# Layer 1's feed-forward-to-projection stretch as one program, with token tiles between context tiles

## The edit

The five programs become one, `middle()`. All engines walk through one list of events. W events turn, cut and keep layer 1's key and value weights (2 x 8 slabs); K, V and B make the keys and values of a context tile and turn its keys; A, S, T and F take a token tile through a norm, scaling, turning and the feed-forward product; G and P turn a slab of query weights and make queries or new keys with features along the rows, for 4 and for 3 token tiles. The feed-forward part scales each row by its own largest value instead of all rows by one. Layer 0's program stores its turned, cut context tiles to DRAM (1 MB each) and `middle()` reads them from there; that program also issues the loads of the first three and of the key and value weights at its end.

```diff
-        scratch[L] = (dram(f"qT{n}_d", (L.kvh, L.d, G, TOKENS)),
-                      (dram(f"kT{n}_d", (L.kvh * L.d, BATCH * CTX) if L.normed else (L.units, L.d, CTX)), dram(f"kl{n}_d", (L.kvh, L.d, TOKENS))),
+        scratch[L] = (dram(f"qT{n}_d", (L.kvh, L.d, G, TOKENS) if L.normed else (L.kvh, G, L.d, TOKENS)),
+                      (dram(f"kT{n}_d", (L.kvh * L.d, BATCH * CTX)), dram(f"kl{n}_d", (L.kvh, L.d, TOKENS))),
                       (dram(f"v{n}_d", (BATCH * CTX, L.kvh * L.d)), dram(f"vl{n}_d", (TOKENS, L.kvh * L.d))),
...
-                            if i >= NX:
-                                t = i - NX
-                                sp.wait_ge(x_lo, 2 * i + 2)
-                                sp.dma_start(xT_d[t], f32(xt[:, i % 2, :, :, :])).then_inc(xt_stored[i % 2], 16)
+                            sp.wait_ge(x_lo, 2 * i + 2)
+                            sp.dma_start(xT_d[i], f32(xt[:, i % 2, :, :, :])).then_inc(xt_stored[i % 2], 16)
...
                     store_q(NQ * TT - 1)
                     finish(more)
+                    for c, w in enumerate((wk1, wv1)):
+                        sp.dma_start(w1_raw[:, c], w.rearrange("(m p) k -> p m k", p=P)).then_inc(w1_loaded[c], 16)
+                    for i in range(3):
+                        sp.dma_start(f32(xc[:, i, :, :, :]), xT_d[i]).then_inc(xc_loaded[i], 16)
...
-                        if i >= NX + 2:
-                            act.wait_ge(xt_stored[p], 16 * len([t for t in range(i - NX) if (NX + t) % 2 == p]))
+                            act.wait_ge(xt_stored[p], 16 * (i // 2))
...
-                                 qT_d[g, :, :, b * QLEN:(b + 1) * QLEN]).then_inc(qk_loaded[p], 16)
+                                 (qT_d[g] if L.normed else qT_d[g].rearrange("h d s -> d h s"))[:, :, b * QLEN:(b + 1) * QLEN]).then_inc(qk_loaded[p], 16)
...
+        def middle():
+
+            L, D, CW = L1, L1.d, L1.cw
+            NX = (BATCH * CTX + P - 1) // P
+            FS = CW // P
+            NF = HID * 3 // 2 // P
...
+            pb = [ps(st, f"mid_pb{i}", [P, BANK]) for i in range(8)]
+            kb, vb, bb, fb, tb = pb[0], pb[1], pb[2], pb[3:5], pb[5:7]
+            ob = [pb[0], pb[2], pb[3], pb[4]]
...
+            def events():
+
+                for k in range(KS):
+                    yield ("W", k)
+                yield ("K", 0)
+                for k in range(KS):
+                    yield ("W", KS + k)
+                yield ("V", 0)
+                yield ("A", 0)
+                yield ("B", 0)
+                ahead = {1: [("A", 1), ("WM", 0), ("WM", 1), ("WM", 2), ("WM", 3)],
+                         2: [("WM", 4), ("WM", 5), ("WM", 6), ("WM", 7), ("WS", 0)],
+                         3: [("WC", 0), ("WC", 1), ("WC", 2)],
+                         4: [("WC", 3), ("WC", 4), ("WC", 5), ("S", 0)],
+                         5: [("WC", 6), ("WC", 7), ("S", 1), ("T", 0)],
+                         6: [("T", 1)]}
+                for i in range(1, 7):
+                    yield ("K", i)
+                    yield from ahead[i]
+                    yield ("V", i)
+                    yield ("B", i)
+                for t in range(TT):
+                    yield ("F", t, 0)
+                    if t + 2 < TT:
+                        yield ("A", t + 2)
+                    yield ("F", t, 1)
+                    yield ("K", 7 + t)
+                    if t + 2 < TT:
+                        yield ("S", t + 2)
+                    elif t == TT - 1:
+                        yield ("A", TT)
+                    yield ("V", 7 + t)
+                    yield ("B", 7 + t)
+                    if t + 2 < TT:
+                        yield ("T", t + 2)
+                for t in range(TT):
+                    yield ("K", 14 + t)
+                    yield ("T", TT + t)
+                    yield ("V", 14 + t)
+                    if t + 1 < TT:
+                        yield ("A", TT + t + 1)
+                    yield ("B", 14 + t)
+                for i in range(21, NX):
+                    yield from tile(i)
+                yield ("G", 0)
+                yield ("G", 1)
+                for f in range(FS):
+                    yield ("P", f, 0)
+                    yield ("P", f, 1)
+                for t in range(TT):
+                    yield ("V", NX + t)
+                    if t == 0:
+                        yield ("G", 2)
+                    elif t == 2:
+                        yield ("G", 3)
+                for f in range(NF):
+                    yield ("P", FS + f, 0)
+                    yield ("P", FS + f, 1)
+                    if f + 4 < NF:
+                        yield ("G", f + 4)
+
+            order = list(events())
...
+                    def turn_w(s):
+                        c, k = s // KS, s % KS
+                        if k == 0:
+                            pe.wait_ge(w1_loaded[c], 16)
+                        if s >= 2:
+                            pe.wait_ge(w_lo, s - 1)
+                        for m in range(FS):
+                            last = pe.transpose(tb[s % 2][:, m * P:(m + 1) * P], w1_raw[:, c, m, k * P:(k + 1) * P], ident[:])
+                        last.then_inc(w_turned, 1)
+
+                    def keys(i):
+                        r, p = rows(i), i % 3
+                        pe.wait_ge(xc_loaded[p], 16 * (i // 3) + 16)
+                        if i:
+                            pe.wait_ge(k_out, i)
+                        for k in range(KS):
+                            if i == 0:
+                                pe.wait_ge(w_lo, k + 1)
+                            last = product(pe, kb[0:r, 0:CW], xc[:, p, 0, k, 0:r], xc[:, p, 1, k, 0:r],
+                                           w1[:, 0, 0, k, :], w1[:, 0, 1, k, :], k == 0, k == KS - 1)
+                        last.then_inc(k_done, 1)
...
+                    def columns(f, g):
+                        n = 2 * f + g
+                        if n == 0:
+                            pe.wait_ge(t_lo, 4 * TT)
+                            pe.wait_ge(k_out, NX)
+                            pe.wait_ge(b_out, NX)
+                            pe.wait_ge(f_added, 2 * TT)
+                        if n >= 4:
+                            pe.wait_ge(p_out, n - 3)
+                        if f < FS:
+                            s_hi, s_lo = (w1[:, 0, a, :, f * P:(f + 1) * P] for a in range(2))
+                        else:
+                            pe.wait_ge(q_lo, 2 * (f - FS) + 2)
+                            s_hi, s_lo = (wq[(f - FS) % 4][:, a] for a in range(2))
+                        for k in range(KS):
+                            last = product(pe, ob[n % 4][:, 0:width(g)].rearrange("p (t n) -> p t n", n=P), s_hi[:, k, :], s_lo[:, k, :],
+                                           xl[:, group(g), 0, k, :], xl[:, group(g), 1, k, :], k == 0, k == KS - 1)
+                        last.then_inc(p_done, 1)
...
+                            if i + 3 < NX:
+                                sp.wait_ge(v_done, i + 1)
+                                sp.dma_start(f32(xc[:, (i + 3) % 3, :, :, :]), xT_d[i + 3]).then_inc(xc_loaded[(i + 3) % 3], 16)
...
+                @block.gpsimd
+                def _(pool):
+                    pool.wait_ge(wf_most, 1)
+                    pool.partition_all_reduce(most[:], most[:], P, bass.bass_isa.ReduceOp.max).then_inc(wf_reduced, 1)
+                    for k in range(KS):
+                        pool.wait_ge(wf_hi_s, k + 1)
+                        pool.tensor_tensor(wf_lo[:, k, :], wf[:, k, :], f32(wf_hi[:, k, :]), ALU.subtract).then_inc(wf_lo_s, 1)
...
+                        elif e[0] == "WC":
+                            k = e[1]
+                            if k == 0:
+                                act.wait_ge(wf_chain, 4)
+                                scale_w(0)
+                            if k + 1 < KS:
+                                scale_w(k + 1)
+                            high_w(k)
...
+                    def spread(t):
+                        p = t % 2
+                        dve.wait_ge(l_done, t + 1)
+                        dve.tensor_reduce(top[:, t:t + 1], xn[:, p, :], AX.X, ALU.max, apply_absolute_value=True).then_inc(topped, 1)
+                        dve.wait_ge(topped, t + 1)
+                        dve.tensor_scalar(top[:, t:t + 1], top[:, t:t + 1], 1e-12, None, ALU.max).then_inc(floored, 1)
+                        dve.wait_ge(floored, t + 1)
+                        dve.reciprocal(scl[:, t:t + 1], top[:, t:t + 1]).then_inc(flipped, 1)
+                        dve.wait_ge(flipped, t + 1)
+                        dve.tensor_scalar(scl[:, t:t + 1], scl[:, t:t + 1], LIMIT, None, ALU.mult).then_inc(ranged, 1)
+                        dve.wait_ge(wf_chain, 6)
+                        dve.tensor_tensor(fac[:, t:t + 1], top[:, t:t + 1], back[:], ALU.mult).then_inc(factored, 1)
+                        dve.wait_ge(scaled, t + 1)
```

(231 more changed lines are left out.)

596 lines of the change are left out of this document (312 added, 284 removed).

## The computation

```python
x = x + tanh(g_xattn[0]) * L0_xattn(layernorm(x), ctx)
# from here ...
x_scale = 448 / max(max(abs(xn)), EPS)          # xn = layernorm(x)
w_scale = 448 / max(max(abs(weight)), EPS)
x = x + tanh(g_ffn[0]) * (clip(xn * x_scale) @ clip(weight * w_scale)) / (x_scale * w_scale)
xn = layernorm(x)
hidden = concatenate([ctx, xn], axis=1)
q = xn @ Wq.T        # 1024 -> 16 heads of 96
k = hidden @ Wk.T    # 1024 -> 4 heads of 96, for 3000 context rows and 896 tokens
v = hidden @ Wv.T
# ... to here is the changed stretch
x = x + tanh(g_xattn[1]) * attention(q, k, v) @ Wo.T
x = x + tanh(g_ffn[1]) * L1_ffn(layernorm(x))
```

## The kernel as it stood

| | before |
|---|---|
| time, median of 3 runs | 2929.01 us (2927.01 to 2930.03) |
| time of the profiled execution | 2927.43 us |
| span of the profiled execution | 2925.7 us |
| TensorE (PE) busy | 2799.5 us, 96% |
| VectorE (DVE) busy | 1175.9 us, 40% |
| ScalarE (ACT) busy | 1129.0 us, 39% |
| GpSimd (POOL) busy | 666.9 us, 23% |
| matmuls and transposes on TensorE | 14380 |
| bytes moved by DMA | 267.31 MB, mean 91 GB/s |

### Profiler output for the unedited kernel

The page is one execution under the profiler, slowest core; times in us unless marked ns, Lnnn a source line. Parts: engine busy times, 40 slices in busy tenths (PEclk is TensorE's granted clock), DMA queues, the critical chain, the costliest instruction groups (busy, mean ns, idle before and its releaser), DMA issues. The chain is left out here.

```text
span 2925.7 us, 38922 instructions
## 1 busy us (share of the span) xinstructions
PE 2799.5 (96%) x14380; PEld 2392.9 (82%) x14380; DVE 1175.9 (40%) x2196; ACT 1129.0 (39%) x2549; POOL 666.9 (23%) x619
## 2 busy tenths in 40 slices
PE   8999999999999998999999999697998999899997
PEld 6888888788788877888888888476998999688884
DVE  3112111222333336665656565544111111777755
ACT  4222222222333347555545554343322222655533
POOL 3000000000111107556555554030000000544420
PEclk9999999999999998999999999798998999899998
DMA  5122222222533326333333332101341232433312
GB/s 180 65 65 71 66 66 67 76 107 102 195 97 101 91 74 198 114 109 107 105 101 108 108 105 61 58 1 56 98 124 42 90 95 79 119 91 86 83 28 66
DMA packets 306181, 267.31 MB, mean 91 GB/s; under 512 B 132594, under 2 KB 263018, under 8 KB 304210
## 3 DMA queue, kind: packets, MB, share of 16 engines
q1 hardware_dynamic: 304914, 262.83, 29.4%
q10 hardware_dynamic: 1088, 2.10, 0.2%
HBM read 189.61 MB, written 75.25 MB: 91 GB/s over the span
## 5 line engine op out<-in xcount | busy, mean ns | idle before, releaser
L45 PE MATMUL pb<-p_w,p_xt 128*128 128x512 f32 (+1 forms) x992 | 397.3, 401 | 2.7 <-DVE p_w L1289 2.3
L47 PE MATMUL pb<-p_w,p_xt 128*128 128x512 f32 (+1 forms) x992 | 388.9, 392 | 0.0
L46 PE MATMUL pb<-p_w,p_xt 128*128 128x512 f32 (+1 forms) x992 | 387.7, 391 | 0.0
L1707 ACT ACTIVATE at_p<-pb,at_nmax 112x487 f32<-112x487 f32 x256 | 171.4, 671 | 327.3 <-DVE at_nmax L1782 327.3
L1073 POOL TENSOR_TENSOR p_w<-p_raw,p_w 128x512 fp32r<-128x512 f32 x48 | 68.5, 1437 | 964.6 <-ACT p_w L1189 964.6
L1297 DVE TENSOR_REDUCE p_inv<-p_sq 128x4 f32<-128x512 f32 (+1 forms) x62 | 42.6, 686 | 472.9 <-ACT p_sq L1196 472.9
L45 PEld LDWEIGHTS pb<-p_w,p_xt 128*128 128x128 f32 (+1 forms) x992 | 185.4, 187 | 43.1 <-DVE p_w L1289 3.1
L47 PEld LDWEIGHTS pb<-p_w,p_xt 128*128 128x128 f32 (+1 forms) x992 | 185.1, 187 | 42.5
L46 PEld LDWEIGHTS pb<-p_w,p_xt 128*128 128x128 f32 (+1 forms) x992 | 185.7, 187 | 38.1
L1552 POOL TENSOR_TENSOR at_k<-at_kr,at_k 128x488 fp32r<-128x488 f32 (+1 forms) x94 | 116.5, 1239 | 366.6 <-DVE at_k L1796 366.6
L45 PE MATMUL pb<-p_w,p_xq 128*128 128x512 f32 x448 | 180.2, 402 | 2.2 <-DMA p_xq<-xT_d 2.2
(11 more groups left out here) (245 smaller groups left out, 6535.5 us busy)
## 6 DMA issues: line engine op xcount, KB each, us to landing
p_raw<-in_L_xattn_Wq_dram SPq DMA_DIRECT2D x32, 512.0 KB, 4.2
at_raw<-in_L_xattn_Wo_dram SPq DMA_DIRECT2D x64, 256.0 KB, 2.8
qT_d<-p_qstage SPq DMA_DIRECT2D x56, 256.0 KB, 2.7
at_qr<-qT_d SPq DMA_DIRECT2D x64, 224.0 KB, 3.1
at_rb<-rT_d SPq DMA_DIRECT2D x64, 224.0 KB, 3.5
at_kr<-kT_d SPq DMA_DIRECT2D x64, 187.5 KB, 2.9
at_vr<-v_d SPq DMA_DIRECT2D x64, 187.5 KB
kv_xin<-in_ctx_dram SPq DMA_DIRECT2D x24, 500.0 KB
```

The costliest lines, as they stand in the source:

```text
L45: pe.matmul(out, stat_hi, mov_hi, start=start, stop=False)
L46: pe.matmul(out, stat_hi, mov_lo, start=False, stop=False)
L47: return pe.matmul(out, stat_lo, mov_hi, start=False, stop=stop)
L1707: act.activation(pr[:, p, h, 0:KVLEN], s[m % 3][0:QLEN, 0:KVLEN], ACT.Exp, bias=nmax[:, p, h:h + 1], accum_out=rsum[:, p, h:h + 1]).then_i ...
```

## Expected

TensorE was taken to bound the kernel, 96% busy over 2925.7 us. Terms 87 + 4 + 41 - 18 - 6 - 4 gave 104 us less, taken as 107: 2822 us, between 2800 and 2852 8 times in 10.

## Timing with the edit

Change in run time: -4.0%.

The kernel after takes 2811.14 us (median of 4, 2810.40 to 2811.97), the kernel before 2929.45 us in the same series. The ratio is 0.9598, 95% interval 0.9581 to 0.9614: 118.3 us less.

A forecast was written before the change was run, and what follows sets the result against it.

The forecast's parts named there:

- held up only at the borders: Layer 0's attention end to layer 1's start, 629 us: TensorE, 96% busy overall, would be delayed only where programs meet.
- 380 transposes fewer, worth 41 us: Context tiles, queries, new keys and weight slabs: 732 transposes become 352, each saving about 0.107 us where TensorE is full.
- Products even but for 4 us: Queries and new keys: 840 products of 384 columns become 360 of 512 and 360 of 384, saving perhaps 4 us.
- 87 us lost in three slow stretches: Program borders: stretches of 52, 43 and 29 us hold about 10, 17 and 10 us of full-clock work.
- 24 us of new costs: Turning first key and value slabs at low clock, 18 us; woven feed-forward waits, slow first products, late weight chain, 6.
- late weight chain: Woven feed-forward tiles: weights ready late, sharing about 6 us with waits and slow first products.
- 63 us net of gaps: Between the two attentions: 87 us of border losses recovered, less new costs of 18 and 6 us.
- Layer 0's stores cost 4 us: Layer 0's projections: 1 MB stored per context tile, mostly hidden, costing 4 us at the crowded start.
- The rival, in which every store holds a tile back by 5 us: Layer 0's projections: late stores delay 24 tiles, 120 us in all, giving 2942 us; slower by over 0.2% given 0.03.
- a second count: Whole change: a count from the ground up gave about 110 us less, against the sum's 104; 107 was taken.

## Review

### Why the prediction came out right in direction and range, and where its sum was off

The main cause of the 118.3 us is the order of the work inside the one program, and next to it stand 380 transposes fewer on TensorE. With nothing but that order undone (all feed-forward tiles, then the second norm, then the context tiles) the kernel took 2883.2 us, 72.7 us of the gain lost. What the order hides is the chain through VectorE, ScalarE and GpSimd that scales and cuts the feed-forward weights, and the norms: bare, they made TensorE wait 63 us, woven 2.7. With the second norm alone put back in one piece the kernel took 2836.1 us, some 25 us more than 2811.1.

The forecast was 2822 us, 107 us less, in a range of 2800 to 2852; measured was 2811.1. Its steps:

- **That TensorE sets the time and is held up only at the borders: right in the main.** Before, TensorE waited 18.6 us for the weights' low parts and 24.6 us in the two norms, at a clock of 0.54 to 0.72. In the kernel after, the part behind the entry runs 482 us at a mean clock of 1.00 with 6 us idle. The name "border" was loose, though: four program ends put back in the undone order cost 6.9 us together, and the chains behind them, bare, cost ten times that.
- **380 transposes fewer, worth 41 us: right.** With 372 of them added to the kernel after, it took 2850.1 us, 39.7 us more, 0.107 us each as the forecast took from the trace.
- **Products even but for 4 us: mis-sized.** Steps of 0.2266 us for 512 columns and 0.1735 for 384 give 840 x 0.1735 = 145.7 us before and 360 x (0.2266 + 0.1735) = 144.0 after: 1.7 us.
- **87 us lost in three slow stretches: right for them, short for the path.** By count (the path's length less its products and transposes at their steps of full clock) the three lost 42, 26 and 19 us, but the whole path lost 94. The hand-over to layer 1's attention, for which the sum had no term, fell as well, from 12.4 to 9.8 us.
- **24 us of new costs, 18 for turning the first key and value weights and 6 for waits and slow starts behind: the total was right by luck.** By count the kernel after loses 23 us, of which the entry is only 10.7 and the rest 12. The woven feed-forward tiles cost nothing. The late weight chain did cost something: the turn of the first token tile waited 2.65 us for VectorE, busy with weight slabs, and with slow products behind it that place lost 4.6 us. Another 5.2 us lie in the first of the tokens' projections.
- **So 63 us net of gaps: this is the term that was too small.** It measured 94 - 23 = 71 us, and 74 with the hand-over: 7 us came from outside the three stretches, 1 from the new costs, 3 from the hand-over. Order and program ends put back cost 79.6 us together, 5 more. These 5 belong to the kernels with the order undone: with everything put back the kernel took 2.3 us longer than before, though by count it has 2.6 us less work (8 transposes fewer, and the products' 1.7 us), so it loses some 5 us more in gaps than the kernel before did. Where it loses them was not settled.
- **Layer 0's stores cost 4 us: not seen, and the reason given rested on a misread row.** The 7 to 21 us taken for the landing of seven stores were those of the four loads of 1 to 3 MB behind them. The stores' landing took 3.8 us in the median in the kernel after, with tiles about 24 us apart, and the loads behind them are issued at 744.9 us against 745.3 before. The last product of layer 0's attention starts between 1858.2 and 1861.2 us in the six traces that have the stores and at 1858.9 in the one without: 0.7 us earlier to 2.3 later. No run left the stores out alone, so a cost below that scatter stays open. The rival, in which every store holds a tile back by 5 us, did not occur.

The forecast's sum was 41 + 4 + 63 - 4 = 104, moved to 107 on a second count; the measured terms are 40.6 + 1.7 + 74 = 116, against 118.3 for the whole. The gap term was 11 us too small, the products' 2 too large, and the stores' charge of 4 was not seen. With order, program ends and 372 transposes all put back the kernel took 2931.1 us, a ratio of 1.0008 (0.9998 to 1.0018) to before, so nothing else that the change brought is worth more than a few us, net.

On the clock: with the second norm alone in one piece, TensorE came in at a granted clock of 1.00 (2.4 GHz). Between the norm's tiles it was busy 3.4 of 10 us and the clock was 0.50 to 0.51 (1.2 GHz); under steady products behind it was 1.00 again. The Trainium skill, page "TensorE: Matmul & The Clock Gate", Part 1, says that "the default state is throttled, and activity releases the throttle". The trace agrees with that. Of the 25 us that the bare second norm cost, 20.2 are waits and the other 5 fit slow work.

### What to carry to other kernels

When programs that each fill one engine stand in a row, count the engine's work at full speed on the whole path and take it from the path's length: the rest is the most that an interleaved order can give back. Look for chains of other engines (norms, scales, cuts) that need no result of an independent stream of products beside them, and put one piece of chain behind each piece of that stream; joining the programs without changing the order gives little, 7 us of 80 here. A transpose saved where TensorE is full was worth its step here, 0.107 us. Check which transfers a landing time in the profile belongs to before a term is built on it.

### What the runs showed that was not expected

Four program ends cost only 1.7 us each when the order around them stayed the same. A store of 1 MB for each of 24 tiles, 24 MB in all, cost nothing that can be seen in a stretch where TensorE was full: the load behind them was issued 0.4 us earlier than before.

Products of fp32r parts took 0.2266 us for 512 columns and 0.1735 us for 384 at a clock of 1.00. From these two sizes that is 0.415 ns a column and 14 ns for each product on top. The Trainium skill, page "TensorE: Matmul & The Clock Gate", section "Wait — 56ns, not 53.3ns?", has 215.7 ns for 512 columns, with a fixed part of about 2.5 ns. Here the measured 226.6 ns decides. Nothing in the sums above rests on the page's figure.
